# The first expert layer's norm by groups inside the second attention, first projections into idle banks, decay powers summed on GpSimd

## The diff under test

It drops the norm's block after experts 0. The second attention's block now loads the expert rows itself, after a wait on the scatters; VectorE (group 0) or GpSimd (groups 1 to 3) adds the residual, and each group is normed on VectorE with the root as Ln and Exp on ScalarE: groups 0 and 1 ahead of the first score, groups 2 and 3 within quads 1 and 2. Of group 0's projections, the first query's, second key's and second query's go to banks 4, 5 and 6; the second query's and the values' come after the first score. The powers are made two in each group of the first attention and summed there by GpSimd. In both expert layers GpSimd casts the next slot's row indices ahead of the scatter that waits for the output; in layer 0 it no longer waits for the scatters at the block's end.

```diff
+    def raise_power(self, nc, m, act, powers, h):
+        if h == 0:
+            act.wait_ge(self.negated, 1)
+        nc.scalar.activation(powers[:, h, :], m.c("lag"), ACT.Exp, scale=self.theta[:, h:h + 1]).then_inc(self.powered, 1)
...
-        ch.link(nc.vector.tensor_reduce(decay[:, :], powers[:, :, :].rearrange("p h n -> p n h"), X, ALU.add))
...
+        pool.wait_ge(self.powered, h + 2)
+        if h:
+            pool.wait_ge(self.summed, h)
+        nc.gpsimd.tensor_tensor(decay[:, :], powers[:, 0, :] if h == 0 else decay[:, :], powers[:, h + 1 if h == 0 else h, :], ALU.add).then_inc(self.summed, 1)
...
# first attention
+                        if here(g) and n in (9, 10):
+                            next_params.raise_power(nc, m, act, weights.powers, 2 * g + n - 9)
...
-                next_params.raise_powers(nc, m, act, weights.powers)
...
+                    if here(g):
+                        next_params.sum_powers(nc, m, pool, weights.powers, 2 * g)
# experts
+                    if j == 0:
+                        keep_row(0)
+                    if j + 1 < SLOT_TILES:
+                        keep_row(j + 1)
                     pool.wait_ge(rows_kept, j + 1)
                     pool.wait_ge(y_kept, j + 1)
...
-                pool.wait_ge(y_out, 16 * SLOT_TILES)
+                if norm:
+                    pool.wait_ge(y_out, 16 * SLOT_TILES)
...
-                if next_params:
-                    next_params.sum_powers(nc, m, dve, ch, weights.powers)
-        norm_all(nc, m, s, slots_out, norm)
+        if norm:
+            norm_all(nc, m, s, slots_out, norm)
# second attention: SyncE
+                sp.wait_ge(y_out, 16 * SLOT_TILES)
+                for g in range(GROUPS):
+                    y_rows = io["expert_out0"][g * GTOK:(g + 1) * GTOK, :].rearrange("(t p) d -> p t d", p=P)
+                    sp.dma_start(x4_all[:, g * GT:(g + 1) * GT, :], y_rows).then_inc(y_here[g], 16)
# TensorE
                 def turn_x(g):
                     take(x_kept, g + 1)
+                    pe.wait_ge(x_normed, g + 1)
...
+                        if g == -1 and n == 1:
+                            project(0, w_k, 0, keys_kept)
+                            project_first(w_q, 0, banks[4])
+                            project_first(w_k, 1, banks[5])
                         if here(g):
                             score(Q)
+                        if Q == 0:
+                            project_first(w_q, 1, banks[6])
+                            project_values(0)
...
-                        if here(g + 1):
+                        if here(g + 1) and g >= 0:
                             if n == 1:
                                 project(g + 1, w_k, 0, keys_kept)
# ScalarE
+                root_x(0)
...
+                        if Q == 0:
+                            keep_queries(0, 1)
...
+                        if g == -1 and n == 1:
+                            root_x(1)
+                        if g == 0 and n in (1, 2):
+                            root_x(n + 1)
# GpSimd
+                for g in range(1, GROUPS):
+                    at = slice(g * GT, (g + 1) * GT)
+                    pool.wait_ge(y_here[g], 16)
+                    nc.gpsimd.tensor_tensor(x4_all[:, at, :], x4_all[:, at, :], x_all[:, at, :], ALU.add).then_inc(x_added, 1)
# VectorE: vary_x is the add (group 0), bn_stats and bn_aggr; norm_x waits for the root and norms 4 tiles
+                dve.wait_ge(params.decayed, 1)
+                vary_x(0)
+                norm_x(0)
...
+                        if g == -1 and n == 0:
+                            vary_x(1)
+                        if g == 0 and n in (1, 2):
+                            vary_x(n + 1)
                         if here(g):
                             top_scores(Q, 1)
...
+                        if Q == 0:
+                            keep_values(0)
+                        if g == -1 and n == 1:
+                            norm_x(1)
+                        if g == 0 and n in (1, 2):
+                            norm_x(n + 1)
```

More of the change, by code:

```diff
@@ L209, in __init__ @@
         self.decay, self.negated, self.decayed = s.sb("decay", [P, 3 * P]), s.sem("negated"), s.sem("decayed")
+        self.powered, self.summed = s.sem("powered"), s.sem("summed")
     def negate(self, nc, dve):
@@ L213, in negate, with sum_powers @@
         nc.vector.tensor_scalar(self.theta[:, :], self.theta[:, :], -1.0, None, ALU.mult).then_inc(self.negated, 1)
[L215 to L221, removed]
-        decay = self.decay
-        dve.wait_ge(self.decayed, 1)
-        ch.link(nc.vector.tensor_reduce(decay[:, :], powers[:, :, :].rearrange("p h n -> p n h"), X, ALU.add))
-        ch.link(nc.vector.tensor_scalar(decay[:, :], decay[:, :], float(HD1) ** -0.5 / H1, -1.0, ALU.mult, ALU.add))
-        ch.link(nc.vector.tensor_tensor(decay[:, :], decay[:, :], m.c("lag_ok"), ALU.mult))
-        nc.vector.tensor_scalar(decay[:, :], decay[:, :], 1.0, None, ALU.add)
+    def raise_power(self, nc, m, act, powers, h):
+        if h == 0:
+            act.wait_ge(self.negated, 1)
+        nc.scalar.activation(powers[:, h, :], m.c("lag"), ACT.Exp, scale=self.theta[:, h:h + 1]).then_inc(self.powered, 1)
+    def sum_powers(self, nc, m, pool, powers, h):
+        decay = self.decay
+        pool.wait_ge(self.powered, h + 2)
+        if h:
+            pool.wait_ge(self.summed, h)
+        nc.gpsimd.tensor_tensor(decay[:, :], powers[:, 0, :] if h == 0 else decay[:, :], powers[:, h + 1 if h == 0 else h, :], ALU.add).then_inc(self.summed, 1)
+        pool.wait_ge(self.summed, h + 1)
+        if h:
+            nc.gpsimd.tensor_tensor(decay[:, :], decay[:, :], powers[:, h + 1, :], ALU.add).then_inc(self.summed, 1)
+        else:
+            nc.gpsimd.tensor_scalar(decay[:, :], decay[:, :], 1.0, None, ALU.mult).then_inc(self.summed, 1)
+        if h + 2 == H1:
+            pool.wait_ge(self.summed, H1)
+            nc.gpsimd.tensor_scalar(decay[:, :], decay[:, :], float(HD1) ** -0.5 / H1, -1.0, ALU.mult, ALU.add).then_inc(self.summed, 1)
+            pool.wait_ge(self.summed, H1 + 1)
+            nc.gpsimd.tensor_tensor(decay[:, :], decay[:, :], m.c("lag_ok"), ALU.mult).then_inc(self.summed, 1)
+            pool.wait_ge(self.summed, H1 + 2)
+            nc.gpsimd.tensor_scalar(decay[:, :], decay[:, :], 1.0, None, ALU.add).then_inc(self.decayed, 1)
     def fetch(self, io, sp):
@@ L253, in build_program @@
         h_all = shared.sb("h_all", [P, TILES, P + 1])
+        y_all = shared.sb("y_all", [P, SLOT_TILES, P])
+        y_out = [shared.sem(f"y_out{n}") for n in range(2)]
         pick_all = shared.sb("pick_all", [P, TILES, E], BF16)
@@ L258, in build_program @@
             layer0_attention(nc, io, shared, attention0, attention1, weights, x1_all, res_all, h_all, pick_all)
-            experts(nc, io, shared, 0, weights, h_all, pick_all, Norm(res_all, x1_all, res_all), attention1)
+            experts(nc, io, shared, 0, weights, y_all, y_out[0])
         x4_all = x1_all
@@ L262, in build_program @@
             weights = ExpertWeights(nc, io, shared, weights_ctx, 1)
-            layer1_attention(nc, io, shared, attention1, weights, res_all, x4_all, h_all, pick_all, prob_all)
-            experts(nc, io, shared, 1, weights, h_all, pick_all, Norm(x4_all, res_all, x4_all, prob_all, out))
+            layer1_attention(nc, io, shared, attention1, weights, y_out[0], res_all, x4_all, h_all, pick_all, prob_all)
+            experts(nc, io, shared, 1, weights, y_all, y_out[1], Norm(x4_all, res_all, x4_all, prob_all, out))
 def layer0_mixer(nc, io, m, x1_all, next_params):
@@ L1652, in scatter, with experts @@
             self.nc.gpsimd.indirect_dma_start(slots_in, bass.IndirectOffsetOnAxis(ap=self.slot[:, t:t + 1], axis=0), h_all[:, t, :], None).then_inc(self.scattered, 16)
-def experts(nc, io, m, layer, weights, h_all, pick_all, norm, next_params=None):
+def experts(nc, io, m, layer, weights, y_all, y_out, norm=None):
     banks, c = m.banks, m.c
@@ L1672, in experts @@
         hid = [s.sb(f"hid{k}", [P, F2]) for k in range(TURN)]
-        y_all = s.sb("y_all", [P, SLOT_TILES, P])
         d_done = s.sem("d_done")
@@ L1677, in experts @@
         x_here = [s.sem(f"x_here{j}") for j in range(SLOT_TILES)]
-        y_out = s.sem("y_out")
         turned, x_kept, rows_kept, staged, raised, sided, bent, bent_too, lowered, y_kept = (s.sem(n) for n in (
@@ L1698, in _, with keep_row @@
             def _(pool):
-                for j in range(SLOT_TILES):
+                def keep_row(j):
                     pool.wait_ge(rows_bound, j + 1)
                     nc.gpsimd.tensor_copy(row[:, j:j + 1], row_f[:, j:j + 1]).then_inc(rows_kept, 1)
+                for j in range(SLOT_TILES):
+                    if j == 0:
+                        keep_row(0)
+                    if j + 1 < SLOT_TILES:
+                        keep_row(j + 1)
                     pool.wait_ge(rows_kept, j + 1)
@@ L1830, in _, with layer1_attention @@
```

(64 more changed lines are left out.)

## What the kernel has to compute

```python
x = _layernorm(x + L0_ffn(x))          # x + expert output, then the norm: mean and variance over 128
# L1 attention, h = 8 heads of hd = 16, on t = 256 tokens of each sequence
q, k, v = (x @ W for W in (Wq, Wk, Wv))
n = pos[:, None] - pos[None, :]
decay_mask = where(n >= 0, mean(exp(-theta * maximum(n, 0)), axis=-1), 0)   # mean over 8 heads
scores = (q k^T / sqrt(hd)) * decay_mask, -inf where n < 0
out = softmax(scores) @ v              # then a norm per head, gamma, beta, Wo, bo
x = _layernorm(x + out)
```

## Baseline

| | before |
|---|---|
| median of 3 runs | 864.23 us (862.21 to 866.15) |
| the profiled execution's own time | 860.08 us |
| its span in the profile | 858.2 us |
| TensorE busy | 571.5 us (67%) |
| VectorE busy | 407.7 us (48%) |
| ScalarE busy | 341.9 us (40%) |
| GpSimd busy | 239.7 us (28%) |
| mean granted TensorE clock | 0.803 of full speed |

### Profiler output for the unedited kernel

How to read it: one execution, slowest core, us unless ns; L and a number is a source line. 1 busy time by engine, 2 the same in 40 slices (tenths; PEclk the granted TensorE clock), 3 DMA queues, 4 the chain that set the end, 5 groups by cost and what they waited for, 6 DMA issues and landing times. The chain is left out here.

```text
span 858.2 us, 24520 instructions
## 1 busy us (share of the span) xinstructions
PE 571.5 (67%) x10042; PEld 417.5 (49%) x10042; DVE 407.7 (48%) x1384; ACT 341.9 (40%) x784; POOL 239.7 (28%) x291
## 2 busy tenths in 40 slices
PE   3997646655786683458878873593278879645960
PEld 2445645655344342345555552493146657435960
DVE  2667632220313636624446244366536667543535
ACT  1346101101341442236564653372138876513530
POOL 1002504960100000222212333275101131572554
PEclk9999776675796897559999995597569998756995
DMA  8920000000000000391000000222492000003113
GB/s 180 155 49 7 4 5 5 5 5 5 2 2 3 1 1 0 96 400 70 2 1 2 14 14 9 73 60 77 136 391 88 2 1 2 13 26 84 41 33 98
DMA packets 48846, 46.38 MB, mean 54 GB/s; under 512 B 24512, under 2 KB 41216, under 8 KB 48736
## 3 DMA queue, kind: packets, MB, share of 16 engines
q1 hardware_dynamic: 44704, 37.99, 16.1%
q0 software_dynamic: 2496, 5.13, 1.8%
q10 hardware_dynamic: 1536, 1.69, 0.7%
HBM read 20.68 MB, written 24.11 MB: 52 GB/s over the span
## 5 line engine op out<-in xcount | busy, mean ns | idle before, releaser
L1190 ACT ACTIVATE attn_probs<-psum,attn_bound 128x768 f32<-128x768 f32 x64 | 55.8, 897 | 53.2 <-PE psum L1044 53.2
L387 PE MATMUL psum<-mixer_br,mixer_at 32*32 32x64 f32 (+1 forms) x2560 | 48.3, 238 | 27.9 <-issue 27.9
L387 PEld LDWEIGHTS psum<-mixer_br,mixer_at 32*32 32x32 f32 x2560 | 43.7, 130 | 31.0 <-issue 31.0
L1704 POOL DMA_INDIRECT expert_out<-moe_y_all,moe_row x46 | 44.8, 975 | 41.7 <-DVE moe_y_all L1820 32.5
L1723 PE MATMUL psum<-moe_x_t,moe_w_now 128*128 128x128 f32 x368 | 54.3, 295 | 0.0
L2061 ACT ACTIVATE attn_scores<-attn_scores,attn_minus_top 128x128 f32<-128x128 f32 (+1 forms) x128 | 47.8, 454 | 7.2 <-DVE attn_minus_top L2263 7.2
L1723 PEld LDWEIGHTS psum<-moe_x_t,moe_w_now 128*128 128x128 f32 x368 | 49.0, 207 | 0.5
L2258 DVE CUSTOM_DVE_ANT_0 attn_scores<-psum,attn_params_decay 128x128 f32<-128x128 f32 (+1 forms) x128 | 38.0, 353 | 23.2 <-PE psum L1914 23.2
L1737 PE MATMUL psum<-weights_w,moe_hid 128*128 x276 | 38.9, 278 | 0.9 <-DVE moe_y_all L1820 0.9
L2055 ACT COPY attn_probs_t<-psum 128x384 f32<-128x384 f32 x64 | 27.6, 480 | 24.3 <-PE psum L1924 24.3
L1737 PEld LDWEIGHTS psum<-weights_w,moe_hid 128*128 128x128 f32 x276 | 35.0, 194 | 1.3 <-issue 1.3
(11 more groups left out here) (407 smaller groups left out, 1515.5 us busy)
## 6 DMA issues: line engine op xcount, KB each, us to landing
sorted<-empty SPq DMA_DIRECT2D x18, 967.5 KB, 14.1
project_tri<-taps_padded SPq DMA_DIRECT2D x4, 1024.0 KB, 16.2
weights_w<-experts_W SPq DMA_DIRECT2D x2, 2048.0 KB, 9.3
moe_x_all<-sorted SPq DMA_DIRECT2D x46, 64.5 KB, 1.9
x_all<-x SPq DMA_DIRECT2D x4, 256.0 KB, 8.1
x_all<-expert_out SPq DMA_DIRECT2D x4, 256.0 KB, 3.7
res_all<-expert_out SPq DMA_DIRECT2D x4, 256.0 KB, 3.9
out<-x_all SPq DMA_DIRECT2D x4, 256.0 KB, 2.3
```

The costliest lines, as they stand in the source:

```text
L387: last = nc.tensor.matmul(level(b)[hs, n, cols], at[hs, b * SCH + n, :], br[hs, b * SCH + n, cols], start=True, stop=True)
L1190: nc.scalar.activation(probs[:, N % SLOTS, :, :], psum[:, 2 * (N % 2):2 * (N % 2) + 2, 0:SC], ACT.Exp, bias=bound[:, 2:3], scale=float(HD0 ...
L1704: nc.gpsimd.indirect_dma_start(slots_out, bass.IndirectOffsetOnAxis(ap=row[:, j:j + 1], axis=0), y_all[:, j, :], None).then_inc(y_out, 16)
```

## Expected

Between last expert scatter and second attention's first score, engines were taken to hand one another short pieces, none busy for long. Terms -15 - 7 + 4 + 4 + 1.5 - 1 = -13.5, say -16 for the clock, gave 848 us, range 840 to 857.

## Timing with the edit

The edit saved 1.4% of the run time.

The changed kernel takes 854.69 us (median of 4 runs, 851.78 to 857.69) against 865.19 us (4 runs, 862.21 to 869.21): a ratio of 0.9859, 95% interval 0.9815 to 0.9903. Beside the first four experiments the kernel before was timed again, 866.33 us over 26 runs; beside the last three it took 866.44 us (11 runs) and 866.57 us (6 runs). The ratios of the experiments are to these.

The account below looks back on a forecast made before the run.

Parts of the forecast that it names:

- VectorE's sum of the powers at the end of experts 0: End of experts 0: said to hold the block until 595.38; without it the second block opens near 592, loads near 593.
- Transpose of group 0 15 us earlier: Last expert scatter to group 0's transpose: predicted near 600.5 instead of 615.44, 15 us earlier.
- the set-up: Before group 0's transpose in the second attention: predicted to hide under the loads.
- Three projections without waits to gain 7 us: Transpose to second attention's first score: three projections without eviction waits take 6.2 us instead of 13.1 for five, gaining 7 us.
- About 4 us for the second query projection and the values between scores 0 and 1: Second attention: these projections, now standing between score 0 and score 1, were predicted to give back about 4 us.
- an earlier rise of the clock: TensorE's clock, 0.5 through the projections, may rise sooner without gaps: sum of -13.5 us taken as -16.
- 4 us for norms within the quads: Second attention: norms of groups 2 and 3 join VectorE's order, roots queue behind four exponentials on ScalarE; 4 us allowed.
- 1.5 us for the powers in the first attention: First attention: eight powers of about 0.6 us enter ScalarE among exponentials that wait for TensorE, costing 1.5 us.
- About 1 us from casting the row indices ahead at the end of the last experts: Last expert drain: casting rows ahead was predicted to shorten it by about 1 us.
- the 8 us given back in the second attention: Second attention: 4 us for the second query projection and values, plus 4 us for the norms of groups 2 and 3.

Follow-up runs that it names:

- the first four experiments: Changed kernel with norm block back 860.31 us, one projection bank 865.03 us, GpSimd's sums in experts 0 854.5 us; kernel before with the powers' part alone 869.58 us.
- the last three: Changed kernel with norms of groups 2 and 3 one quad later 850.83 us, powers at first attention's end and sums in experts 0 849.29 us, those norms left out 853.65 us.

## Afterwards

### Why the forecast was right in sign and near in size

The main cause is the shorter way from the last expert scatter to the second attention's first score, 39.6 us before and 19.7 after. With the norm put back into a block of its own the kernel took 860.31 us, with the projections put back into one bank 865.03 us, against 854.69 us with both changed and 866.3 us before. The second difference is clear of the noise; the first is not, but its stage is: from the scatter to the transpose of group 0 it took 24.3 us in place of 13.2. The powers' part made alone on the kernel before took 869.58 us, 3.3 us more (ratio 0.9999 to 1.0064). Put together, 5.6 + 10.3 - 3.3 = 12.6 us, near the 11.6 us between 866.3 and 854.7. 848 us was forecast, so the gain came out at 10.5 us in place of about 16.

- The forecast took VectorE's sum of the powers at the end of experts 0 for what held the next block back, and let the second block open as the last scatter was issued, its loads 2.2 us after that scatter's start. This is the step that failed. The next block's load came 4.61 us after the scatter's start with the sum, and 4.62 us without it when the powers' part was made alone; the last experts, which never had a sum, had 4.58 us. Dropping GpSimd's wait for the scatters saved 0.5 us, so the loads came 4.1 us after the scatter's start, 1.9 us later than forecast. What fills that time stays open: in the three traces without this wait that record it, the last scatter landed 2.2 us after its start, and the block opened 1.9 us after that.
- Transpose of group 0 15 us earlier: measured from the last scatter, 11.5 us (24.7 to 13.2). Besides the 1.9 us above, the set-up did not quite hide under the loads as forecast: group 0's rows landed 2.8 us after their load was issued (607.18), but VectorE, whose set-up waits for GpSimd's clears, began its addition at 608.23, 1 us later. The addition took 1.71 us beside GpSimd's additions of the other groups; other VectorE additions of this shape in the same trace took 0.69 us.
- Three projections without waits to gain 7 us: 8.4 us in the changed kernel. They run back to back. In three runs that have them so, TensorE's granted clock was still 0.50 until the first score, and the stage took 7.1 us, a gain of 7.8 us; in the changed kernel and two others the clock rose ahead of the first score, and it took 6.0 to 6.6 us.
- About 4 us for the second query projection and the values between scores 0 and 1: nearly nothing. At the higher clock they took 2.2 us, in place of 4.2 us at 0.50 in the kernel before, and with the norm in its own block the exponentials took 102.3 us against 101.2 before. These 2 us and the 0.9 us less from the first score to the first exponential are about the 2.5 us that the forecast allowed for an earlier rise of the clock.
- 4 us for norms within the quads: 2.7 us. The exponentials of the second attention took 105.0 us with them and 102.3 with two of the norms left out. VectorE waited 4.1 us for two roots; with the norms moved one quad later that wait was gone, but the length in its trace was not, as the statistics still stood ahead of the copy of keys that TensorE's queue waits for.
- 1.5 us for the powers in the first attention: too small. Its exponentials took 2 to 3 us longer with the powers among them, and as long as before (132.2 us) with the powers at the end and GpSimd's sums in the experts; that kernel took 849.29 us.
- About 1 us from casting the row indices ahead at the end of the last experts: 0.3 us, 1.65 to 1.37 us from the last output's write to the last scatter.
- GpSimd's sums were not priced at all. In the changed kernel's trace two small VectorE additions met them and took 1.47 and 0.80 us in place of 0.19, and the way to the experts was 2.7 us longer. With the sums moved into the experts the median stayed at 854.5 us, so on average they cost less than the runs resolve.

That the sum came near is in part luck. The way to the transpose was taken too short by 3.5 us and the first attention too cheap by up to 4.3 us, while the 8 us given back in the second attention came out at 3.8 us.

In the two traces the stages sum to -0.5 - 11.0 - 8.4 - 0.9 (first score to first exponential) + 3.8 + 3.1 + 2.7 = -11.2 us. The two traces themselves differ by only 4.8 us: 3.3 us of the rest lie ahead of the first attention, where the code is unchanged, 2.8 us behind the second attention's last exponential, where only the row casts differ, and 0.3 us in the first experts. Open is where 3 of the 5 us went that the medians gave when the powers moved to the end; no stage shows them, and the two intervals touch, so they may be noise.

### What to carry to other kernels

Before an operation is moved off the end of a block, look for a second block of the same kind that never had it: here the last experts had the same 4.6 us without VectorE's sum of the powers. Work put into a loop of in-order queues costs its own time and also what queues behind it on the other engines, so what is taken off one side should be priced by the stage that receives it. Where one bank serialises producers and evictions, idle banks give the evictions back and keep TensorE without gaps.

### What the runs showed of the hardware

A block's end behind a GpSimd scatter was long even where nothing waited for the scatter's landing: from the end of its issue to the first instruction of the next block 3.2 us in the changed kernel (601.18 to 604.35; the first instructions of GpSimd and ScalarE, which wait for no scatter, came at 604.36), and 3.1 us at the end of the first attention in the kernel before (540.89 to 543.94), against 1.0 us behind VectorE's last norm there (610.13 to 611.11). Where the landing is recorded it came first: with GpSimd's sums moved into the experts, the last scatter started at 598.25, landed at 600.49, and the block opened at 602.39.

Additions on VectorE with two operands in SBUF were held up by GpSimd's additions (1.47 us in place of 0.19 for 128x32, 1.71 in place of 0.69 for 128x512), while the reduction between them, with one operand, took its 0.18 us. The Trainium skill, GPSIMD Engine Reference, section Specifications, says that GpSimd's interfaces to SBUF are shared with VectorE, with contention for VectorE's instructions in a two-port mode or with two SBUF inputs; the trace agrees.

With gaps between the projections the granted clock stayed low. Windows of the kernel before, then of the changed one, then of the one with GpSimd's sums moved into the experts from its first projection to its first score (length, busy time and count of PE, PEld, DVE, ACT and POOL, then the clock, DMA share and GB/s):

```profile
620.00:625.00 5.00, 4.07 (x4) 1.00 (x4) 0.79 (x2) 0.00 (x0) 0.00 (x0) 0.50 1.06 296
625.00:630.00 5.00, 3.65 (x10) 2.00 (x10) 0.00 (x0) 1.17 (x2) 0.00 (x0) 0.50 1.05 373
```

```profile
613.00:618.00 5.00, 3.82 (x8) 1.93 (x9) 2.08 (x11) 0.58 (x1) 0.00 (x0) 0.50 1.03 347
618.00:623.00 5.00, 5.00 (x33) 2.98 (x32) 2.92 (x15) 0.99 (x3) 0.00 (x0) 0.88 1.08 303
```

```profile
613.50:618.80 5.30, 5.25 (x7) 1.95 (x7) 0.69 (x1) 0.99 (x3) 0.00 (x0) 0.50 1.06 308
```

With a gap of about 0.7 us between projections it stayed at 0.50 (1.2 GHz) until the scores began. With the projections back to back it rose before the first score in three traces, the changed kernel's among them, and not in three others, where it was still 0.50 there and 0.91 to 0.97 in the 4 to 5 us behind it. So the rise came sooner, but not always in time for the projections.
